# Row sums of an attention softmax: from ones matmuls to accumulated exponentials

**Trace summary.** One profiled execution on the slowest core, in us unless ns is written; L12 is line 12 of the kernel. 1 busy time (PEld: TensorE's weight loads), 2 busy tenths in 40 slices (PEclk: granted clock), 3 DMA queues, 4 the chain that ended last, 5 costly groups with the idle time before them and its releaser, 6 DMA issues.

```text
span 3042.0 us, 50846 instructions
## 1 busy us (share of the span) xinstructions
PE 2919.0 (96%) x20128; PEld 2436.2 (80%) x20128; DVE 2172.6 (71%) x5559; ACT 1449.9 (48%) x2369; POOL 487.1 (16%) x246
## 2 busy tenths in 40 slices
PE   5899999999999999999999999999999999999977
PEld 4688888887888888888887888888888887888855
DVE  5477777767777677777767777677777767777665
ACT  3455554445445355454445545355454445545322
POOL 1212111101111012111111111012111111111000
PEclk9999999999999999999999999999999999999979
DMA  2000000000000000000000000000000000000000
GB/s 104 4 1 3 6 3 6 3 1 6 3 6 3 6 1 3 6 3 6 3 1 6 3 6 3 6 1 3 6 3 6 3 1 6 3 6 1 5 1 4
DMA packets 19404, 19.28 MB, mean 6 GB/s; under 512 B 1120, under 2 KB 17888, under 8 KB 19040
## 3 DMA queue, kind: packets, MB, share of 16 engines
q1 hardware_dynamic: 19168, 16.03, 1.6%
HBM read 11.84 MB, written 4.19 MB: 5 GB/s over the span
## 4 chain that ended last, share of the span: by engine, by line
PE 73%; DVE 16%; POOL 5%; ACT 3%; issue 3%; DMA 0%; SPq 0%; POOLq 0%; DVEq 0%; ACTq 0%
PE PS L508 24%; PE PS L589 16%; PE PS L754 11%; PE PS L574 8%; POOL rn L480 3%; PE PS L609 2%; PE PS L673 2%; PE PS L651 2%; PE PS L560 2%; ACT arena L844 2%; PE PS L660 2%; POOL prs L485 1%; PE PS L627 1%; DVE arena L977 1%; DVE ss L964 1%
## 5 line engine op out<-in xcount | busy, mean ns | idle before, releaser
L911 ACT ACTIVATE arena<-PS 128x512 f32<-128x512 f32 x400 | 238.7, 597 | 773.7 <-PE PS L508 773.7
L589 PEld LDWEIGHTS PS<-vx,pT 128*128 128x128 f32 x4096 | 488.1, 192 | 39.6 <-issue 20.9
L589 PE MATMUL PS<-vx,pT 128*128 128x128 f32 x4096 | 505.9, 276 | 5.7 <-DVE arena L986 3.3
L1184 DVE SCALAR_TENSOR_TENSOR arena<-arena,PS 128x512 f32<-128x512 f32 x400 | 274.0, 685 | 271.3 <-ACT arena L911 269.5
L754 PEld LDWEIGHTS PS<-WF,arena 128*128 128x128 f32 x3200 | 385.4, 192 | 42.8 <-issue 33.7
L754 PE MATMUL PS<-WF,arena 128*128 128x128 f32 x3200 | 410.6, 278 | 3.3 <-DVE xr L1205 1.7
L480 POOL TENSOR_TENSOR rn<-ss,half_neg 128x16 f32<-128x16 f32 x128 | 372.0, 2932 | 167.3 <-DVE ss L965 167.3
L508 PE MATMUL PS<-xTh,WH 128*128 128x512 f32 x864 | 379.5, 439 | 7.5 <-DVE arena L1184 6.7
L485 POOL TENSOR_TENSOR prs<-parg,half_neg 128x8 f32<-128x8 f32 (+1 forms) x64 | 74.5, 1164 | 1855.7 <-DVE parg L1070 961.6
L821 ACT ACTIVATE pT<-PS 128x1024 f32<-128x1024 f32 x256 | 258.4, 1022 | 189.4 <-PE PS L574 189.4
L508 PE MATMUL PS<-xTl,WH 128*128 128x512 f32 x864 | 344.5, 399 | 0.0
(11 more groups left out here) (149 smaller groups left out, 4537.9 us busy)
## 6 DMA issues: line engine op xcount, KB each, us to landing
xin<-in_x SPq DMA_DIRECT2D x32, 128.0 KB, 2.1
out_x<-xr SPq DMA_DIRECT2D x16, 256.0 KB, 2.3
arena<-in_wr SPq DMA_DIRECT2D x7, 512.0 KB, 6.0
WF<-in_wf SPq DMA_DIRECT2D x1, 2240.0 KB, 14.3
arena<-in_wr SPq DMA_DIRECT2D x2, 578.0 KB, 7.0
arena<-in_wr SPq DMA_DIRECT2D x1, 196.0 KB, 7.4
arena<-in_wr SPq DMA_DIRECT2D x1, 144.0 KB, 5.8
VEC<-in_vec SPq DMA_DIRECT2D x1, 128.0 KB, 3.4
```

The source lines that it names most:

```text
L589: last = pe.matmul(bank(A_OUT)[:, c0:c0 + P], pT[:, g % 3, e, kc, qc * P:qc * P + P], vx_flat[:, v0:v0 + P], start=(kc == 0), stop=(kc == 1))
L911: act.activation(th[:, s % 2, :], bank(B_TWO), ACT.Tanh, scale=0.5).then_inc(m.th_ready.sem, 1)
L1184: dve.scalar_tensor_tensor(gated[:, s % 2, :], th[:, s % 2, :], 1.0, bank(B_TWO), ALU.add, ALU.mult)\
```

**Timings so far.**

- median of 3 runs: 3045.8 us (3045.78 to 3048.3)
- the profiled execution: its own time: 3043.77 us
- the profiled execution: span in the trace: 3042.0 us
- mean granted TensorE clock: 0.99
- busy: TensorE matmuls (PE): 2919.0 us, 96%
- busy: VectorE (DVE): 2172.6 us, 71%
- busy: ScalarE (ACT): 1449.9 us, 48%
- busy: GpSimd (POOL): 487.1 us, 16%
- chain of waits: TensorE / VectorE / GpSimd / ScalarE: 73% / 16% / 5% / 3%

**Reference program.**

```python
nx = _rmsnorm(X, g1)
Q  = (nx @ Wq.T).reshape(B, S, H, dk).transpose(0, 2, 1, 3)    # H = 4, dk = 32, S = 256
Kc = nx @ Wkc.T
Vc = nx @ Wvc.T
scores = jnp.einsum('bhsd,btd->bhst', Q, Kc) * scale
attn = jax.nn.softmax(scores, axis=-1)
out  = jnp.einsum('bhst,btd->bhsd', attn, Vc)
X = X + out.transpose(0, 2, 1, 3).reshape(B, S, d) @ Wo.T
```

**Patch.** ScalarE's exponentials write their row sums as well (`accum_out`). A new VectorE step `f_share` takes reciprocals of these sums (128 x 8) and copies each to 32 columns. A new TensorE step `f_wide` multiplies that by the identity, which transposes it, and ScalarE copies the result out of PSUM; `f_values` multiplies by it. The second half of `f_values` on TensorE, the ones matmuls, and the wide reciprocal are gone. The three orders are written anew over their whole length, the `l_` and `m_` parts too; TensorE's has 7 `warm` steps of two matmuls per unit in place of 22.

```diff
 PE_ORDER = """                                  (up to the first a_scores)
-    a_qk:0,0,0 a_qk:0,0,1 f_turn_x a_qk:0,1,0 f_project a_qk:0,1,1 f_scores:0 f_scores:1 warm:0,0 warm:0,3 a_v:0
-    warm:0,1 f_turn:0 f_turn:1 a_v:1 f_scores:2 warm:0,4 f_scores:3 f_values:0 a_pairs:0,0,0 f_turn:2 f_turn:3
-    a_pairs:0,0,1 f_values:1 a_pairs:0,1,0 warm:3,0 warm:3,2 f_out a_pairs:0,1,1 warm:3,3 warm:3,4 warm:3,1
-    a_scores:0 a_scores:1 a_scores:2 m_turn_x:0 warm:3,6 a_values:0
+    a_qk:0,0,0 a_qk:0,0,1 f_turn_x a_qk:0,1,0 f_project a_qk:0,1,1 f_scores:0 f_scores:1 a_v:0 f_turn:0 f_turn:1
+    f_scores:2 a_v:1 warm:0,1 a_pairs:0,0,0 f_scores:3 f_wide:0 f_values:0 a_pairs:0,0,1 f_turn:2 f_turn:3
+    a_pairs:0,1,0 f_wide:1 f_values:1 a_pairs:0,1,1 f_out a_scores:0 a_scores:1 warm:3,0 a_scores:2 m_turn_x:0
+    a_values:0
 ...
 DVE_ORDER = """                                 (the same stretch)
-    f_turn_x a_qk:0,0,0 a_qk:0,0,1 f_project a_qk:0,1,0 f_scores:0 f_scores:1 a_scale:0,0,0 a_qk:0,1,1 f_turn:0
-    a_scale:0,0,1 f_turn:1 a_scale:0,1,0 f_scores:2 f_scores:3 f_values:0 f_turn:2 f_turn:3 a_scale:0,1,1
-    f_values:1 a_pairs:0,1,0 f_out a_pairs:0,1,1 f_norm f_centre a_norm:1 m_turn_x:0
+    f_turn_x a_qk:0,0,0 a_qk:0,0,1 f_project a_qk:0,1,0 f_scores:0 f_scores:1 a_scale:0,0,0 f_turn:0
+    a_scale:0,0,1 f_turn:1 a_qk:0,1,1 f_scores:2 f_share:0 a_scale:0,1,0 f_scores:3 a_scale:0,1,1 f_values:0
+    f_share:1 f_turn:2 f_turn:3 a_pairs:0,1,0 f_values:1 a_pairs:0,1,1 f_out f_norm f_centre m_turn_x:0
 ...
 TensorE
+            def f_wide_of(i, b):
+                pe.wait_ge(f_share_ready.sem, f_share_ready.at(i, b + 1))
+                if b:
+                    pe.wait_ge(f_o.sem, f_o.at(i, 1))
+                for q in range(2):
+                    last = pe.matmul(bank(f_out_bank(1 - b))[:, q * P:q * P + P], f_spread[:, 2 * b + q, :], ident[:, :],
+                                     start=True, stop=True)
+                last.then_inc(f_wide_psum.sem, 1)
+
             def f_values(i, b):
                 pe.wait_ge(f_pT_act.sem, f_pT_act.at(i, 2 * b + 2))
                 pe.wait_ge(f_pT_dve.sem, f_pT_dve.at(i, 2 * b + 2))
-                if b == 0:
+                if b:
+                    pe.wait_ge(f_wide_ready.sem, f_wide_ready.at(i, 1))
+                else:
                     pe.wait_ge(fv_ready.sem, fv_ready.at(i, 1))
-                for sums in range(2):
-                    for kc in range(2):
-                        for h in range(FH):
-                            last = pe.matmul(bank(f_out_bank(b))[h * FD:h * FD + FD, sums * SEQ:sums * SEQ + SEQ],
-                                             ones[:, 0:FD] if sums else fv[:, 2 * b + kc, :],
-                                             fpT[:, :, 2 * h + kc, :], start=(kc == 0), stop=(kc == 1))
+                for kc in range(2):
+                    for h in range(FH):
+                        last = pe.matmul(bank(f_out_bank(b))[h * FD:h * FD + FD, 0:SEQ], fv[:, 2 * b + kc, :],
+                                         fpT[:, :, 2 * h + kc, :], start=(kc == 0), stop=(kc == 1))
                 last.then_inc(f_o_psum.sem, 1)
 ScalarE, f_scores
                         last = act.activation(fp[:, s % 2, e, q, :], bank(f_banks(s) + e)[:, q * SEQ:q * SEQ + SEQ], ACT.Exp,
-                                              bias=nm[:, s % 2, 2 * e + q:2 * e + q + 1])
+                                              bias=nm[:, s % 2, 2 * e + q:2 * e + q + 1],
+                                              accum_out=f_sums[:, s // 2 * 2 + q, s % 2 * 2 + e:s % 2 * 2 + e + 1])
 ScalarE
+            def f_wide_of(i, b):
+                act.wait_ge(f_wide_psum.sem, f_wide_psum.at(i, b + 1))
+                act.activation(f_wide[:, b, :], bank(f_out_bank(1 - b), SEQ), ACT.Copy).then_inc(f_wide_ready.sem, 1)
 VectorE
+            def f_share_of(i, b):
+                dve.wait_ge(f_p.sem, f_p.at(i, 2 * b + 2))
+                share = f_share[:, 2 * b * FH:2 * (b + 1) * FH]
+                sums = f_sums[:, 2 * b:2 * b + 2, :].rearrange("p t h -> p (t h)")
+                link(chain_b, i, dve.reciprocal(share, sums))
+                dve.tensor_copy(f_spread[:, 2 * b:2 * b + 2, :].rearrange("p t (h d) -> p (t h) d", d=FD),
+                                share.unsqueeze(2).broadcast_to([P, 2 * FH, FD])).then_inc(f_share_ready.sem, 1)
+
             def f_values(i, b):
-                o = bank(f_out_bank(b))
                 dve.wait_ge(f_o_psum.sem, f_o_psum.at(i, b + 1))
-                link(chain_b, i, dve.reciprocal(f_share[:, b, :], o[:, SEQ:2 * SEQ]))
-                dve.tensor_tensor(foT[:, b, :], o[:, 0:SEQ], f_share[:, b, :], ALU.mult).then_inc(f_o.sem, 1)
+                dve.wait_ge(f_wide_ready.sem, f_wide_ready.at(i, b + 1))
+                dve.tensor_tensor(foT[:, b, :], bank(f_out_bank(b), SEQ), f_wide[:, b, :], ALU.mult).then_inc(f_o.sem, 1)
```

More of the change, by code:

```diff
@@ L92 @@
 PE_ORDER = """
-    a_qk:0,0,0 a_qk:0,0,1 f_turn_x a_qk:0,1,0 f_project a_qk:0,1,1 f_scores:0 f_scores:1 warm:0,0 warm:0,3 a_v:0
-    warm:0,1 f_turn:0 f_turn:1 a_v:1 f_scores:2 warm:0,4 f_scores:3 f_values:0 a_pairs:0,0,0 f_turn:2 f_turn:3
-    a_pairs:0,0,1 f_values:1 a_pairs:0,1,0 warm:3,0 warm:3,2 f_out a_pairs:0,1,1 warm:3,3 warm:3,4 warm:3,1
-    a_scores:0 a_scores:1 a_scores:2 m_turn_x:0 warm:3,6 a_values:0 m_router:0 a_scores:3 m_up:0,0 a_values:1
-    a_scores:4 a_values:2 m_up:0,1 a_scores:5 m_down:0,0 m_up:0,2 a_values:3 a_scores:6 m_down:0,1 m_up:0,3
@@ L98 @@
[L98 to L102, removed]
@@ L103 @@
-    a_scores:8 a_scores:9 warm:2,0 a_scores:10 m_turn_x:1 a_values:8 a_scores:11 m_router:1 a_values:9 m_up:1,0
+    a_qk:0,0,0 a_qk:0,0,1 f_turn_x a_qk:0,1,0 f_project a_qk:0,1,1 f_scores:0 f_scores:1 a_v:0 f_turn:0 f_turn:1
+    f_scores:2 a_v:1 warm:0,1 a_pairs:0,0,0 f_scores:3 f_wide:0 f_values:0 a_pairs:0,0,1 f_turn:2 f_turn:3
+    a_pairs:0,1,0 f_wide:1 f_values:1 a_pairs:0,1,1 f_out a_scores:0 a_scores:1 warm:3,0 a_scores:2 m_turn_x:0
+    a_values:0 a_scores:3 m_router:0 a_values:1 m_up:0,0 a_scores:4 m_up:0,1 m_down:0,0 a_values:2 m_up:0,2
@@ new lines @@
+    m_down:0,1 a_scores:5 m_up:0,3 a_values:3 m_down:0,2 a_scores:6 a_values:4 m_up:0,4 a_scores:7 m_down:0,3
+    m_up:0,5 m_down:0,4 m_up:0,6 a_values:5 m_down:0,5 m_up:0,7 m_down:0,6 a_values:6 m_up:0,8 a_values:7
+    m_down:0,7 a_turn:1 a_turn_out:0 a_turn_out:1 m_down:0,8 a_out:0 a_qk:1,0,0 l_turn_x a_qk:1,0,1 a_qk:1,1,0
+    l_project a_qk:1,1,1 l_scores:0 a_v:2 l_scores:1 a_v:3 warm:1,0 a_pairs:1,0,0 l_turn:0 warm:1,1
+    a_pairs:1,0,1 l_values:0 l_turn:1 a_pairs:1,1,0 l_values:1 warm:2,0 a_pairs:1,1,1 l_out a_scores:8
@@ L104 @@
+    a_scores:9 warm:2,5 warm:2,1 a_scores:10 a_values:8 m_turn_x:1 a_scores:11 m_router:1 m_up:1,0 a_values:9
     a_scores:12 m_up:1,1 a_values:10 m_up:1,2 m_down:1,0 m_up:1,3 a_scores:13 m_up:1,4 a_values:11 m_up:1,5
-    m_down:1,1 m_up:1,6 a_scores:14 a_values:12 m_up:1,7 m_down:1,2 m_up:1,8 a_scores:15 a_values:13 m_up:1,9
+    a_scores:14 m_down:1,1 m_up:1,6 a_values:12 m_up:1,7 a_scores:15 m_down:1,2 m_up:1,8 a_values:13 m_up:1,9
     m_down:1,3 m_up:1,10 a_values:14 m_up:1,11 m_down:1,4 m_up:1,12 m_down:1,5 m_up:1,13 a_values:15 m_up:1,14
-    a_turn:0+ a_turn_out:2 a_turn_out:3 m_down:1,6 m_up:1,15 a_out:1 m_down:1,7
+    a_turn:0+ a_turn_out:2 m_down:1,6 a_turn_out:3 m_up:1,15 a_out:1 m_down:1,7
@@ L108 @@
 """
 ACT_ORDER = """
[L111 to L119, removed]
+    a_qk:0,0,0 a_qk:0,0,1 f_project a_qk:0,1,0 a_qk:0,1,1 f_scores:0 f_scores:1 f_turn:0 a_v:0 f_turn:1 a_v:1
+    f_scores:2 a_pairs:0,0,0 f_wide:0 f_scores:3 a_pairs:0,0,1 f_turn:2 f_turn:3 f_wide:1 f_norm a_scores:0
@@ new lines @@
+    a_scores:1 a_scores:2 m_top_a:0 m_up:0,0 m_top_b:0 a_scores:3 m_up:0,1 m_up:0,2 a_scores:4 m_up:0,3
+    a_scores:5 a_scores:6 m_up:0,4 m_up:0,5 m_up:0,6 a_scores:7 m_up:0,7 a_values:6 m_up:0,8 a_turn_out:0
+    a_turn_out:1 a_qk:1,0,0 a_qk:1,0,1 a_qk:1,1,0 l_project a_qk:1,1,1 l_scores:0 a_v:2 l_scores:1 a_v:3 l_exp:0
+    a_pairs:1,0,0 l_exp:1 a_pairs:1,0,1 l_values:0 l_turn:1 l_values:1 a_scores:8 a_scores:9 a_scores:10
+    a_scores:11 m_top_b:1 m_up:1,0 m_up:1,1 a_scores:12 m_up:1,2 m_up:1,3 m_up:1,4 m_up:1,5 a_scores:13
@@ L120 @@
+    a_scores:14 m_up:1,6 m_up:1,7 m_up:1,8 a_scores:15 m_up:1,9 a_values:14 m_up:1,10 m_up:1,11 m_up:1,12
+    m_up:1,13 m_up:1,14 a_turn_out:2 m_up:1,15 a_turn_out:3
 """
 DVE_ORDER = """
-    f_turn_x a_qk:0,0,0 a_qk:0,0,1 f_project a_qk:0,1,0 f_scores:0 f_scores:1 a_scale:0,0,0 a_qk:0,1,1 f_turn:0
-    a_scale:0,0,1 f_turn:1 a_scale:0,1,0 f_scores:2 f_scores:3 f_values:0 f_turn:2 f_turn:3 a_scale:0,1,1
-    f_values:1 a_pairs:0,1,0 f_out a_pairs:0,1,1 f_norm f_centre a_norm:1 m_turn_x:0 a_values:0 m_router:0
@@ new lines @@
+    a_scale:0,0,1 f_turn:1 a_qk:0,1,1 f_scores:2 f_share:0 a_scale:0,1,0 f_scores:3 a_scale:0,1,1 f_values:0
+    f_share:1 f_turn:2 f_turn:3 a_pairs:0,1,0 f_values:1 a_pairs:0,1,1 f_out f_norm f_centre m_turn_x:0
```

(29 more changed lines are left out.)

**Forecast.** TensorE bounds the kernel on average (96% busy), but latency of the chain of waits bounds the feature-map attention. Savings up to 6 us less costs, net up to 3.6, counted 2.9 us times 16 units: 46 us, giving 3000 us, range 2970 to 3032.

**After the run.** New time over old: 1.003, so close to no change.

The changed kernel took 3053.76 us (median of 10 runs, 3051.86 to 3064.5), the kernel before 3046.39 us (10 runs, 3045.67 to 3049.29): a ratio of 1.003, 95% interval 1.0019 to 1.004. It is slower by 7.4 us, where 46 us less were forecast. The profiled execution took 3064.5 us, the slowest of the ten, so what it shows of disturbances is more than the median has.

A forecast was written before the change was run, and what follows sets the result against it.

The forecast's parts named there:

- The way to slower that was named and thought unlikely: Attention steps: with two thirds of filler gone TensorE idles, its clock falls; 5 us lost per unit, 3080 us; slower 0.11.
- The gain on the chain, 2.9 us a unit: Feature-map attention of each of 16 units: net up to 3.6 us, counted as 2.9 us, times 16: 46 us.
- The removed pieces: Per unit on the chain: ones matmuls, about 0.95 us twice; second wide reciprocal, 1.77 us; about 1 us of warm-ups.
- The four identity matmuls, put at 0.5 us: Added per unit in the feature-map attention: about 0.5 us, said to mostly hide behind the transposes.
- a guessed discount for other chains: Key normalisation and the VectorE queue take over early, so 2.9 us a unit is counted instead of up to 3.6.
- The key scaling moved ahead of the residual additions, up to 1.4 us: VectorE order: first scores need not wait for the 0.70 us addition and its twin; about 1.4 us at most.
- The accumulated sums, charged at 1.5 us a unit: Sixteen sum reads at 187 ns, 3.0 us of ScalarE; half charged to the chain, as reads partly overlap.

**Why the prediction failed.**

The forecast was 3000 us, 46 us faster; the measured time was 3053.76 us, 7.4 us slower (ratio 1.003, 1.0019 to 1.004). Two things make this miss of 53 us. The larger is that the gain on the chain of waits hardly came: a unit whose clock stayed up took 0.35 us less, where 2.9 us were counted. The other is the clock of TensorE, which turned this small gain into a loss and so is the main cause of the slowdown. The new TensorE order dropped filler matmuls (results not read) from the attention step, TensorE then waited 1.68 and 0.73 us for the exponentials, and behind these waits it ran at half clock in six of the first 15 units of the profiled execution. With four filler steps put back into those waits, and nothing else changed, the kernel took 3040.05 us, 13.7 us less and 4.7 us less than the kernel before (ratio 0.9986, 0.9977 to 0.9996). The mean granted clock was 0.979 to 0.983 in the ten executions without this filler and 0.988 to 0.989 in the ten with it.

**The way to slower that was named and thought unlikely.** The prediction said that projections would still fill the stretches and gave 0.11 to slower. This step failed. TensorE did stay busy, about 12 of 14 us in disturbed and undisturbed units alike; what counted was where its remaining waits lie, which the prediction did not look at. The mechanism was the one named; its price was 12 to 14 us and not 80, since a disturbed unit lost about 3 us and not every unit was disturbed. In the profiled executions about 6 us lie in the last unit, 158.3 us in the changed kernel and 152.4 us with the filler back, whose granted clock rose from 0.79 to 0.85. The row sums seem to have a part in it: with the old path in the same new orders, where the exponentials write no sums, the two waits were 1.32 and 0.36 us and one of 15 units saw the half clock, in one profiled execution of each kernel. The Trainium skill, page "TensorE: Matmul & The Clock Gate", section "A second HAM failure mode: psum-queue depth-cycling", tells of a kernel whose TensorE idles briefly between groups of matmuls so often that its clock swings between the two levels. The trace here agrees, with a granted clock of 0.76 over the 14 us around two short waits (1.2 GHz for a part of them) and 1.00 in the next unit.

**The gain on the chain, 2.9 us a unit.** This step failed too: an undisturbed unit gained 0.35 us (182.67 to 182.32). The removed pieces were sized well: a value product with its sums took 1.9 to 2.0 us and takes 1.00 without, and the wide reciprocal of 1.77 us is gone. The four identity matmuls, put at 0.5 us and said to hide for the most part, show in the chain with 0.64 us ahead of the first value product and 0.45 us ahead of the second. What failed was to take the removed pieces off the end of the step, with only a guessed discount for other chains. The second value product now starts 2.2 us later in the unit (24.7 instead of 22.5 us), because the new order puts a projection, filler and a transposition that waits for ScalarE ahead of the last score step; so the output product starts at the same 26.7 us as before. With the new path in the old orders, its small steps well placed, the output product did not move either: the multiplication was done 1.5 us earlier than TensorE came to the product, for its list still held the steps that used to fill the wait for the reciprocal. That kernel took 3040.31 us (ratio 0.9986). In both orders each engine runs its list in sequence, and what stood in TensorE's list ahead of the output product still had to be done first.

**The key scaling moved ahead of the residual additions, up to 1.4 us.** The next unit's first scores did start 2.4 us earlier, and the first mixture starts 1.0 us earlier (33.0 instead of 34.0 us into the unit). Nearly the whole of it, 0.9 us, is still there when the second layer starts. But the additions alone are a small part of this: before, the second scaling started at 908.22 us and the transposition that it reads ended only at 907.92 us, so without the additions it could have started about 0.3 us earlier (timeline of the kernel before):

```profile
906.83 1.09 PE L560 MATMUL PS<-ident,arena 128*128 128x128 f32 x8
...
908.22 1.22 DVE L977 TENSOR_TENSOR arena<-PS,gamma 128x1024 f32<-128x1024 f32 x1
```

The new order also moved that transposition ahead of the output product; the two moves were not run apart.

**The rest of the orders was left out of the sum.** The prediction treated the rewritten second half as neutral. It gave the lead back: there, by the timelines, both key scalings (1.23 us each, with a wait of 1.19 us ahead of the second) stand before the second attention's residual on VectorE. With the second half of the orders from the kernel before, on top of the four filler steps, the kernel took 3026.54 us, 13.5 us less, of which 9 us come from units of 181.7 us and about 4 us from the last unit, to which that half's filler came back as well; order and filler were not run apart.

**The accumulated sums, charged at 1.5 us a unit.** Without the accumulation, sums a constant, the kernel with the four filler steps was 11 us faster, 0.74 us a unit. Eight exponentials with their reads take 3.76 us, without them 3.04, so each of the two pairs is 0.7 us longer, but only one lies on the chain. The charge was double what it should have been, an error on the side of slower. It left out that the longer exponentials also lengthen TensorE's waits for them.

**What is settled and what is not.** The old path in the new orders took 3072.64 us, so in these orders the path itself gains 19 to 20.5 us; in the old orders it made 9 us more or 4 us less, by where its steps stood. The value of the path alone is therefore no one number. An order with the last score step as early as before and the output product right behind the multiplication was not tried, and what is missing of the 46 us beside the 18 of the best kernel here (3044.41 to 3026.54 us) stays unplaced. In the profiled executions the first unit starts at 146.8 us before and at 149 to 153 us in all other kernels; the reason of that difference in the setup stays open.

**What to carry to other kernels.**

When a wait on the critical chain is taken out of a kernel whose engines run fixed lists, look at what stood in the other lists to fill that wait: it now is the wait, and has to be moved as well. Filler matmuls are part of the schedule; before they are dropped, check every remaining wait of TensorE one by one, not the busy share of the stage, and price the granted clock behind it. A rewritten order is a change of its own: read it to its end, the stages that the idea does not touch included, since a lead won in one stage can be given back in the next by one step that stands too early in a list.

**What the runs showed of the hardware.**

Two short waits, 1.68 and 0.73 us with 1.1 us of transpositions between them, were enough for a half-clock stretch in some units and not in others that ran the same instructions in the same order: six of the first 15 had 0.76 over 14 us, the others 1.00. With waits of 1.32 and 0.36 us at the same place, in the kernel with the old path in the new orders, one of 15 units had it. With the waits filled to 0.30 and 0.26 us none of 15 units was longer than 182.4 us. Each of these counts is of one profiled execution.

Reading an accumulated sum shows as an instruction of 212 ns, but most of it overlaps the exponentials around it: eight of them, 1.7 us together, lengthened eight exponentials from 3.04 to 3.76 us, 0.09 us each.
